# Expert stages of a decoder: drains of GpSimd between the pieces, and the rows' reload issued from two engines

**Profiler page.** One profiled execution on the slowest core, in us unless ns is written; L12 is line 12 of the kernel. 1 busy time (PEld: TensorE's weight loads), 2 busy tenths in 40 slices (PEclk: granted clock), 3 DMA queues, 4 the chain that ended last, 5 costly groups with the idle time before them and its releaser, 6 DMA issues. The chain is left out here.

```text
span 2620.3 us, 44668 instructions
## 1 busy us (share of the span) xinstructions
PE 2332.1 (89%) x16148; PEld 1245.9 (48%) x16158; DVE 1566.7 (60%) x2541; ACT 1131.3 (43%) x2060; POOL 1028.6 (39%) x817
## 2 busy tenths in 40 slices
PE   6789988768897997999999999888799999959998
PEld 5533335247885762333333333653622222248887
DVE  6778874764342326666666664347789999572222
ACT  3536665440003333444444444234537777712221
POOL 3621103323441116777777677223620000016665
PEclk8889998889998998999999999988979999979999
DMA  5422212559995562222222221453521211065665
GB/s 151 139 72 67 67 36 83 128 131 328 346 279 163 193 225 68 82 85 76 84 67 94 82 70 54 139 129 92 171 64 40 60 34 38 14 175 163 195 195 138
DMA packets 232364, 315.52 MB, mean 120 GB/s; under 512 B 56069, under 2 KB 173087, under 8 KB 231678
## 3 DMA queue, kind: packets, MB, share of 16 engines
q1 hardware_dynamic: 191244, 241.71, 29.5%
q0 software_dynamic: 35232, 66.39, 10.5%
q10 hardware_dynamic: 5714, 5.11, 0.7%
HBM read 215.59 MB, written 96.83 MB: 119 GB/s over the span
## 5 line engine op out<-in xcount | busy, mean ns | idle before, releaser
L1763 ACT ACTIVATE a_probs<-a_cols 128x512 f32<-128x512 f32 (+3 forms) x896 | 445.2, 549 | 238.3 <-PE a_cols L1699 157.1
L1777 DVE TENSOR_REDUCE a_mxw<-a_rows 128x2 f32<-128x1024 f32 (+1 forms) x448 | 475.4, 1099 | 61.5 <-PE a_rows L1657 38.7
L2230 DVE TENSOR_REDUCE a_mxw<-a_rows 128x2 f32<-128x1024 f32 x248 | 303.5, 1224 | 198.5 <-PE a_rows L2041 195.8
L2209 ACT ACTIVATE a_probs<-a_cols 128x1024 f32<-128x1024 f32 x256 | 261.7, 1024 | 258.8 <-PE a_cols L2086 239.3
L2022 POOL TENSOR_TENSOR a_sums<-a_sums,a_probs 128x1024 f32<-128x1024 f32 x128 | 309.7, 2420 | 101.2 <-ACT a_probs L2209 88.6
L2534 PE MATMUL e_psU<-e_xT,e_w 128*128 128x128 f32 (+1 forms) x1472 | 252.6, 331 | 11.0 <-issue 6.6
L2534 PEld LDWEIGHTS e_psU<-e_xT,e_w 128*128 128x128 f32 x1472 | 229.0, 194 | 32.1 <-issue 10.8
L2022 POOL TENSOR_TENSOR a_sums<-a_probs 128x1024 f32<-128x1024 f32 x64 | 150.2, 2347 | 83.5 <-ACT a_probs L2209 83.5
L1699 PE MATMUL a_cols<-a_qs,a_ks 50*128 50x512 bf16 (+7 forms) x1120 | 171.3, 359 | 4.4 <-ACT a_probs L1763 4.3
L2548 PE MATMUL e_psD<-e_w,e_h 128*128 128x256 f32 x736 | 173.7, 379 | 0.0
L1727 PE MATMUL a_out<-a_probs,a_vs 128*17 128x256 f32 (+4 forms) x2080 | 159.4, 380 | 0.2 <-ACT a_probs L1763 0.2
(11 more groups left out here) (328 smaller groups left out, 3734.9 us busy)
## 6 DMA issues: line engine op xcount, KB each, us to landing
e_w<-in_w SPq DMA_DIRECT2D x46, 1024.0 KB
e_w<-in_w SPq DMA_DIRECT2D x69, 512.0 KB
qk_wide_scratch<-t_f SPq DMA_DIRECT2D x32, 512.0 KB, 2.9
a_qs<-q_scratch SPq DMA_DIRECT2D x228, 64.0 KB, 2.2
vw_scratch<-t_v SPq DMA_DIRECT2D x8, 1040.0 KB, 4.7
g_first_rows<-attn_scratch SPq DMA_DIRECT2D x32, 256.0 KB, 3.2
qk_wide_bf_scratch<-t_fb POOLq DMA_DIRECT2D x32, 256.0 KB, 3.0
g_first_rows<-attn_wide_scratch SPq DMA_DIRECT2D x8, 1024.0 KB, 5.4
```

The lines of the kernel that those rows point to most:

```text
L1763: act.activation(pr[ug % RING][:, 2 * hp + e, c0:512], psC[(2 * at + e) % 3][:, 0:512 - c0], ACT.Exp, scale=scale).then_inc(ex_done, 1)
L1777: dve.tensor_reduce(mxw[w][:, a, hp, :, t % 4:t % 4 + 1], src[:, :, 0:n], AX.X, ALU.max).then_inc(s_free, 1)
L2209: act.activation(pr[i][:], psC[i % 2][:], ACT.Exp, scale=scale).then_inc(ex_done, 1)
L2230: dve.tensor_reduce(mxw[:, j % 2, :, j // 2:j // 2 + 1], src[:], AX.X, ALU.max).then_inc(s_free, 1)
```

**Old kernel.**

| What | Value |
|---|---|
| median of 3 runs | 2621.85 us (2619.28 to 2622.32) |
| profiled execution | 2622.03 us, span 2620.3 us, granted clock 0.94 |
| TensorE busy | 2332.1 us (89%) |
| VectorE, ScalarE, GpSimd busy | 1566.7, 1131.3, 1028.6 us |
| 600 to 790 us, first expert stage: TensorE busy, DMA share, GB/s | 172.43 us, 0.99, 314 |
| 2350 to 2610 us, second expert stage: TensorE busy, DMA share, GB/s | 255.31 us, 0.64, 185 |

**Task.**

```python
def _L0_ffn_ref(...):                      # first expert stage, F = 1024
    assign = jnp.argmax(x @ centroids.T, axis=1)
    h = jax.nn.relu(einsum('etd,efd->etf', xn, w1) + b1[:, None, :])
    y = x[None] + einsum('etf,edf->etd', h, w2) + b2[:, None, :]
    a = sigmoid(x @ centroids.T).T[:, :, None]
    out = einsum('te,etd->td', onehot, a * y + (1.0 - a) * x[None])

def _moe(...):                             # second expert stage, F = 512
    rw, sel = jax.lax.top_k(xf @ gate_w.T, 2); rw = softmax(rw)
    for e in range(E):
        we = jnp.sum(jnp.where(sel == e, rw, 0.0), axis=-1)
        h = silu(xf @ w1[e].T) * (xf @ w3[e].T)
        out = out + h @ w2[e].T * we[:, None]

x = x + _L0_ffn_ref(_layernorm(x), ...)
...
x = x + _L1_ffn_ref(_layernorm(x), ...)    # ends in _moe
```

**Patch.** In both expert stages GpSimd drains behind pieces 3, 7, 11, 15 and 19 (counted from 0). In the first one SyncE issues every other of the eight reloads, and ScalarE, which waits for the same scatters, issues the rest.

```diff
@@ SyncE
                 for p in range(2):
                     sp.wait_ge(stored[p], 16 * RT * uses[p])
                 if reload is not None:
-                    for c in range(NC):
+                    for c in range(0, NC, 2):
                         sp.dma_start(G["X"][:, c * CT:(c + 1) * CT, :],
                                      sums[c * C:(c + 1) * C, :].rearrange("(t p) d -> p t d", p=P)).then_inc(reload[c], 16)
@@ GpSimd
                     scatter(j)
                     if j + 2 < NJ:
                         gather_weights(j + 2)
+                    if (j + 1) % 4 == 0:
+                        pool.drain()
@@ ScalarE
                 in_pieces(act, step)
+                if reload is not None:
+                    for p in range(2):
+                        act.wait_ge(stored[p], 16 * RT * uses[p])
+                    for c in range(1, NC, 2):
+                        act.dma_start(G["X"][:, c * CT:(c + 1) * CT, :],
+                                      sums[c * C:(c + 1) * C, :].rearrange("(t p) d -> p t d", p=P)).then_inc(reload[c], 16)
```

**Forecast.** The prediction took GpSimd, not TensorE alone, to pace the first expert stage's pieces. It summed 2621.85 + 8 (drains) - 3 (gains) = 2626.9 us and predicted 2627 us, range 2617 to 2640.

**Effect.** Run time went up by 0.86%.

| What | Before | After |
|---|---|---|
| median | 2620.64 us (2619.28 to 2622.32, 4 runs) | 2643.01 us (2640.75 to 2646.13, 4 runs) |
| profiled execution, its span | 2622.03 us, 2620.3 us | 2640.75 us, 2639.0 us |
| first turn to last product, first expert stage | 600.52 to 785.0: 184.5 us | 601.30 to 808.9: 207.6 us |
| first turn to end of last scatter, second expert stage | 2362.14 to 2614.85: 252.7 us | 2381.9 to 2634.60: 252.7 us |

The kernel is slower: the ratio is 1.0086, with a 95% interval of 1.0068 to 1.0103, or 22 us. The profile places it. The first expert stage grew by 23.1 us, the second not at all.

The account below looks back on a forecast made before the run.

Parts of the forecast that it names:

- The mechanism: First expert stage: a drain behind every fourth piece stands exactly ahead of the gather, which has no spare time there.
- a gather in the second stage has over 8 us of it: Second expert stage: a gather goes out over 8 us earlier than its landing needs, so drains there cost nothing.
- GpSimd's chain paces the first stage: First expert stage: GpSimd, not TensorE alone, paces the pieces; it stands 3.02 us for a scatter's landing after piece 22's gather.
- what a drain takes: Stage ends: last drains of 7.54 and 6.36 us, less the overlapped scatter, leave about 4 to 6; 4 us estimated in the loop.
- I count two of five in full: +8 us: First expert stage: of five drains, two count in full, since part of the delays comes back in a gap; +8 us.
- The drain expected to fall into the gap: First expert stage: one of the five drains falls where the pieces wait about 11 us for transfers anyway.
- the 11 us of the prediction: First expert stage: the pieces' wait for transfers, about 11 us, where one of the five drains was to fall.
- The gains: Eight loads issued by two engines and a shorter last drain save at most 2 us, the kernel's end 1.2; together about -3.

**Why the prediction missed.**

The kernel became 22 us slower (2620.64 to 2643.01 us) because a drain of GpSimd, about 6 us long, stood in front of the gather for which TensorE has no spare time in the first expert stage. With those five drains alone taken out, the time was 2620.76 us. With all of them kept and the gather sent out one piece earlier, it was 2623.16 us.

- **The mechanism was forecast, and in the main it held.** The prediction said that a drain in the first stage holds back a gather without slack, and that a gather in the second stage has over 8 us of it. The second stage took 252.7 us in both profiles, with drains of over 5 us in it. That GpSimd's chain paces the first stage was too strong: before the change TensorE was busy for the whole 40 us from 720 to 760 us, and with the first stage's drains out, sending the gathers one piece earlier gained nothing (2620.89 beside 2620.76 us). The chain was only just in time.
- **A size was off: what a drain takes.** The prediction put 4 us into the loop, from last drains that left 4 to 6 us beside the scatter. In the loop the idle time ahead of the gathers behind the five drains was 6.37, 6.09, 6.53, 6.66 and 5.91 us, of which 0.30 is usual: about 6.0 us each.
- **The step that failed: "I count two of five in full: +8 us".** The prediction took one drain to fall into a gap in the middle of the stage, where the pieces wait for transfers anyway, and part of the others to come back in it. In its place the stage lost 23.1 us. Four of the five came through. TensorE's waits behind them were 5.81, 6.93, 4.89, 5.82 and 1.28 us, 24.7 us in all. The last one was short because the gather landed sooner: it went out at 796.99 and TensorE went on at 799.70. The drain expected to fall into the gap didn't: with two delays ahead of it the gap was no longer there, and the drain at that place cost 4.89 us. With the drains taken out the gap was back, at 8.8 us. The gap was also put too large: the 11 us of the prediction are near what GpSimd stood there for results (10.74 us ahead of its scatter at 713.56), but TensorE's own idle time was 6.6 us. What the gap gives back is given once, about 7 us, and not for each drain.
- **A term was missing: the clock.** Behind the first long wait the granted clock was at 0.50 (1.2 GHz), and behind all four the eight matmuls that followed took 3.61 to 3.62 us instead of 1.89 us. TensorE's busy time in the stage grew by 7.25 us for the same work, a third of the loss. That is the net growth: the gap had a low clock behind it too, and its 2.2 us went with it. The Trainium skill (TensorE: Matmul & The Clock Gate, "HAM oscillation — how this bites in real kernels") describes waits for transfers between bursts of matmuls after which the next burst starts cold. This case's trace agrees: 0.50 after 5.81 us of waiting, 1.00 ahead of it.
- **The gains were as forecast, about 3 us.** The block's end came 2.0 us sooner after the last scatter and the kernel's end 1.05 us sooner. The first needs both parts of the change: with the reload shared but no drains in the stage, GpSimd's last drain still took 7.54 us and ended the block 5.9 us after the last scatter, against 6.46 before and 4.47 with the change.

The sum as it should have been, from the two profiles: +22.8 us of waiting for gathered rows, +7.25 of low clock, -6.9 of gaps, -3 at the ends, or 20.1 us. The two spans differ by 18.7 us; the rest (-1.4) lies in stages that the change doesn't touch, and is smaller than the spread of the runs. The medians lie 22.4 us apart, as the execution profiled after the change was the fastest of its four.

**What to carry to other kernels.**

Before an instruction is put into an in-order engine's loop, look at what stands behind it and how long its consumer can wait; a place that looks idle (here a scatter's wait for a landing) covers only what comes behind the last urgent transfer, not ahead of it. A drain at the same rate cost 22 us ahead of the gather, and 2 to 3 us by the medians behind it or with one more buffer (with ranges that overlap), about what the 3 us of gains make up. To a wait that a change puts on TensorE, add what the clock takes behind it, by rows at either level: eight matmuls took 3.62 us behind a wait of 5.81 us, the usual 1.89 us behind one of 3.17 us, and 2.54 us behind one of 1.93 us, so the length of a wait alone doesn't tell.

**What the runs showed of the hardware.**

A drain of GpSimd behind a few gathers and scatters takes about 6 us in the loop, although the profile shows the engine idle. In the second stage, where DMA was far less busy (share 0.64 before), the one behind the fourth piece left 5.67 us ahead of the next gather. The drain's own record is longer, as it starts while work before it still runs: the first of these records starts at 639.1, and the scatter ahead of it in the program at 639.35. So the cost is read from the idle time ahead of the next instruction. The ten drains in the loops, then the gather in the second stage, both after:

```profile
L2495 POOLq DRAIN  x10: 8346/9057/9672, 639.1 to 2600.1; - x10
```

```profile
2437.69 0.96 POOL L2453 DMA_INDIRECT e_xg<-rows_scratch,e_fro  x1 [5.67 <-issue]
```

Its time at a stage's end depends on what went before: the first stage's last drain took 7.54 us behind 23 pieces without a drain, and 4.09 us when the one before it lay three pieces back. The landing of the transfers alone doesn't end it. Before the change, SyncE, which waits for all scatters of the stage, went on at 790.52 (the gathers had been used by then), and the drain lasted until 794.0, 3.5 us more; with the change the two came at 814.31 and 814.5. The number of transfers since the last drain doesn't set it alone either: the second stage's pieces have twice as many, and its last drain took 6.36 us before the change. What it waits for stays open.

The record of a gather isn't its duration. It went out at 648.62 and its record ends at 649.57, but TensorE was released by its landing at 654.31. The Trainium skill (Perfetto Trace Analysis, "DMA Instruction — SWDGE (GPSIMD)") says that the end shown for such an instruction is when the descriptors are written, not when the data has moved; the trace agrees, with 4.7 us between the end of the record and the landing.
